# Flat attention: a body's eight gather indices are copied by GpSimd, in place of ScalarE

## The chip, the cores and the metric

The kernel runs on one core of one Trainium2 chip. The metric is the device time of one execution in microseconds; the time before is the median of three runs. The profile is of one further execution.

## What is computed

The program is a chain of graph layers and feed-forward layers over 3125 nodes with 256 features and 103125 edges. The change lies in the first layer, an edge attention with 8 heads of 32, cut here to what matters:

```python
q = (x @ Wq.T).reshape(n, 8, 32) / SCALING
k = (x @ Wk.T).reshape(n, 8, 32)
v = (x @ Wv.T).reshape(n, 8, 32)
attn = einsum('ehd,ehd->eh', k[src], q[dst]) + attn_bias
a = exp(attn - segment_max(attn, dst)[dst])
a = a / segment_sum(a, dst)[dst]
out = segment_sum(v[src] * a[:, :, None], dst)
return out.reshape(n, 256) @ Wo.T
```

Every edge needs the keys and values of its source node, so the rows of a table in memory are gathered by index.

## The kernel before, in words

Nodes are sorted by their number of incoming edges and cut into 25 tiles of 128. Each tile has up to 64 edge slots for each node, worked off in pieces of R = 8 slots. A piece of a tile is a body; a plan, made on VectorE at the start of `attention_phase` (`plan`, L1125 to L1152), lists the bodies one after the other in flat order, with the piece (`piece_of`) and the tile (`tile_of`) of each. In this run there are 116 bodies. Each engine runs the same loop: groups of SETS = 4 bodies, with the four bodies of a group written out. The engines are kept in order by semaphores alone.

- GpSimd first gathers the rows of q (L1044), 25 gathers. Then, for a body in set k, it waits until its indices are there (`index_ready`, L1056) and until the set is free (`released[k]`, L1057), and issues eight indirect DMAs (L1059), each of which fetches one row of 512 numbers (keys and values) for each of the 128 nodes into `got[k]`.
- ScalarE copies a body's eight indices out of `edges`, where they lie nine words apart, into `index[k]` (`find_index`, L1067 to L1069). Where they start follows from a value that it loads into a register (`piece`, L1064). It does so for the first four bodies ahead of the loop, and in the loop for the body four on, behind `stage` (L1071 to L1076), which puts q and the edge bias of the next body in place. It also computes the exponentials (L1090 to L1095) and copies a finished sum out (`copy_sum`, L1079), for which it waits for VectorE's L1182.
- VectorE multiplies keys by q (L1163), sums (L1166), finds the running maximum (L1169), subtracts it (L1171), multiplies the values by the weights (L1174, which also frees the set) and rescales the sum so far (L1180). Ahead of L1180 it waits for ScalarE (`keep_ready`, counted up by L1095) and for TensorE's sum of the body before (`summed`).
- TensorE adds up the eight messages and the rescaled sum with nine matmuls by the identity (L1115).
- SP stores the state of a tile (L1031).

The index of the body four on is copied as soon as ScalarE gets there, while the wait for the free set lies on GpSimd alone.

Of the kernel before, what the change touches and what calls it, by code (L numbers as in the profile page):

```python
# [16 lines left out]
ACT = mybir.ActivationFunctionType  # L17
# [6 lines left out]
TILES = -(-N // P)  # L24
# [669 lines left out]
R = 8  # L694
SETS = 4
SLOTS = 64
MAIN = SLOTS // R
# [227 lines left out]
def rows_at(ap):  # L925
    return bass.IndirectOffsetOnAxis(ap=ap, axis=0)
# [37 lines left out]
def attention_phase(nc, name, a, perm, main_bodies, edges, kv_dram, q_dram, state_dram):  # L964
# [3 lines left out]
    with ExitStack() as ctx:  # L968
# [3 lines left out]
        index = [s.sb(f"index{k}", [P, R], i32) for k in range(SETS)]  # L972
# [17 lines left out]
        piece_of = s.sb("piece_of", [P, ALL_BODIES], i32)  # L990
# [8 lines left out]
        index_ready = s.sem("index_ready")  # L999
        gathered = [s.sem(f"gathered{k}") for k in range(SETS)]  # L1000
        released = [s.sem(f"released{k}") for k in range(SETS)]
# [11 lines left out]
        source = edges[:].rearrange("p t s c -> p (t s) c")  # L1013

        def group_count(eng):
            return eng.value_load(groups[0:1, 0:1], min_val=1, max_val=TILES * MAIN // SETS)

        with nc.Block() as block:

            @block.sync  # L1020
            def _(sp):
                sp.dma_start(ident[:], a["ident"]).then_inc(const_loaded, 16)
                sp.wait_ge(plan_ready, 1)
                with sp.Fori(0, group_count(sp)) as g:
                    for k in range(SETS):
                        b = g * SETS + k
                        t = sp.value_load(tile_of[0:1, bass.ds(b, 1)], min_val=0, max_val=TILES)
                        sp.wait_ge(out_ready, b + 3)

                        sp.wait_ge(stored, 16 * b + 32)  # L1030
                        sp.dma_start(state_dram[bass.ds(t * P, P), :], out[k % 2][:]).then_inc(stored, 16)  # L1031
                sp.wait_ge(stored, group_count(sp) * (16 * SETS) + 32)
                sp.sem_inc(all_stored, 1)

            @block.gpsimd
            def _(pool):
                pool.iota(number[:], [[1, ALL_BODIES]], base=0, channel_multiplier=0, allow_small_or_imprecise_dtypes=True)
                pool.drain().then_inc(number_set, 1)
                for k in range(SETS):
                    pool.sem_inc(released[k], 1)  # L1040
                pool.sem_inc(out_ready, 1)
                pool.sem_inc(stored, 32)
                for k in range(TILES):
                    pool.indirect_dma_start(out=q[:, k, :], out_offset=None, in_=q_dram,  # L1044
                                            in_offset=rows_at(perm[:, k, NODE:NODE + 1])).then_inc(q_loaded, 16)

                def wait_apart(sem, value):


                    pool.wait_ge(sem, value)  # L1050
                    pool.sem_inc(pool_waited, 1)

                wait_apart(plan_ready, 1)
                with pool.Fori(0, group_count(pool)) as g:
                    for k in range(SETS):
                        wait_apart(index_ready, g * SETS + (k + 1))  # L1056
                        wait_apart(released[k], g + 1)  # L1057
                        for r in range(R):
                            pool.indirect_dma_start(out=got[k][:, r, :], out_offset=None, in_=kv_dram,  # L1059
                                                    in_offset=rows_at(index[k][:, r:r + 1])).then_inc(gathered[k], 16)  # L1060

            @block.scalar
            def _(act):
                def piece(b):  # L1064
                    return act.value_load(piece_of[0:1, bass.ds(b, 1)], min_val=0, max_val=TILES * MAIN - 1)

                def find_index(b, k):  # L1067
                    at = piece(b)
                    act.activation(index[k][:], source[:, bass.ds(at * R, R), 0], ACT.Copy).then_inc(index_ready, 1)  # L1069

                def stage(b, v):  # L1071

                    at = piece(b)
                    act.activation(p_q[v][:, 0:F].rearrange("p (a n) -> p a n", a=1), q[:, bass.ds(at // MAIN, 1), :],
                                   ACT.Copy, scale=SCALE)
                    act.activation(prod[v][:, :, :, HD], bias[:, bass.ds(at * R, R), 1:EDGE], ACT.Copy).then_inc(staged, 1)  # L1076

                def copy_sum(v):
                    act.activation(out[v][:, 0:MSG], p_msg[v][:, 0:MSG], ACT.Copy).then_inc(out_ready, 1)  # L1079

                act.wait_ge(plan_ready, 1)
                for k in range(SETS):
                    find_index(k, k)
                act.wait_ge(q_loaded, 16 * TILES)
                stage(0, 0)
                with act.Fori(0, group_count(act)) as g:
                    for k in range(SETS):
                        b, v = g * SETS + k, k % 2
                        act.wait_ge(shifted, b + 1)
                        act.activation(p_weight[v][:, 0:R * HEADS], score[v][:, 0:R, :].rearrange("p r h -> p (r h)"),  # L1090
                                       ACT.Exp).then_inc(weights_ready, 1)

                        act.activation(score[1 - v][:, R, :], peak[v][:], ACT.Identity, bias=first[:, bass.ds(b + 1, 1)])
                        act.activation(keep[v][:], score[v][:, R, :], ACT.Exp)
                        act.activation(msg[v][:, 0:R, :, HD], score[v][:, 0:R, :], ACT.Exp).then_inc(keep_ready, 1)  # L1095
                        act.wait_ge(stored, 16 * b + 16)
                        act.activation(out[v][:, MSG:STATE], peak[v][:], ACT.Copy)
                        stage(b + 1, 1 - v)
                        find_index(b + SETS, k)
                        act.wait_ge(messages_ready, b + 1)  # L1100
                        copy_sum(1 - v)
                act.wait_ge(summed, group_count(act) * SETS + 1)
                copy_sum((SETS - 1) % 2)
# [1036 lines left out]
```

## Time and profile before

| | |
|---|---|
| median of three runs | 6160.84 us (6152.88 to 6163.32) |
| the profiled execution, its own time | 6160.31 us |
| its span in the profile | 6158.8 us |
| busy in the span: TensorE, VectorE, ScalarE, GpSimd | 3907.5, 2619.2, 1354.3, 1087.0 us |
| gathers of the attention loop (L1059) | 928, first at 546.1 us, last at 2082.9 us |

Times in the profile count from the start of the span. The engines are called PE (TensorE; PEld its weight loads), DVE (VectorE), ACT (ScalarE), POOL (GpSimd) and SP (SyncE). An operation's line is that of the kernel's text. In a row of a timeline the brackets hold the idle time of the engine ahead of the operation and what the profile takes to have ended it: "issue" stands for nothing that it shows, "remote" for a signal whose sender it does not know. The ends of matmuls are modelled. Value loads, register work, drains and waits are not counted as busy.

### The profile page before, as it was taken

To read this page: it belongs to the slowest core of one execution; us is meant where nothing else is said; L and a number is where in the kernel's file an instruction comes from. 1 tells how busy PE (TensorE), PEld (TensorE's weight loads), DVE (VectorE), ACT (ScalarE), POOL (GpSimd) and SP (SyncE) were. 2 spreads that over 40 slices of the span, in tenths; PEclk is the share of its full clock that TensorE was granted. 3 is DMA by queue.
4 is the path that set the end of the run, shared out by engine and by line. 5 is a ranking of instruction groups with operands and counts; after the bars stand their busy time and mean duration, and the time that the engine had idled before them with its cause. 6 is when DMAs were issued, how large, how long until landed. Compare 5 with 4: busy or idle time off the path is not lost. (4 is left out here: it accounts for less than half of the span.)

```text
span 6158.8 us, 58554 instructions
## 1 busy us (share of the span) xinstructions
PE 3907.5 (63%) x18927; PEld 3150.0 (51%) x18927; DVE 2619.2 (43%) x3350; ACT 1354.3 (22%) x2799; POOL 1087.0 (18%) x1159
## 2 busy tenths in 40 slices
PE   1041444444444359983777709998389559689999
PEld 1021333333333247762777607776288448567777
DVE  8724555556655431115777622111456420321111
ACT  0000111111111123220344403333055200022222
POOL 0025555555555400011000030000000000000000
PEclk9985676677767669985888858999599779789999
DMA  0034555555555430001333341000254344300000
GB/s 3 11 122 132 149 171 163 174 167 169 166 163 172 126 96 13 17 26 41 128 128 128 164 113 54 16 9 17 60 160 137 106 159 166 107 27 9 9 9 9
DMA packets 296943, 584.35 MB, mean 95 GB/s; under 512 B 76086, under 2 KB 206796, under 8 KB 286764
## 3 DMA queue, kind: packets, MB, share of 16 engines
q0 software_dynamic: 83440, 265.92, 15.0%
q1 hardware_dynamic: 199036, 235.65, 11.3%
q10 hardware_dynamic: 14400, 81.93, 4.0%
q8 instruction: 37, 0.61, 0.0%
q14 instruction: 30, 0.25, 0.0%
HBM read 435.91 MB, written 147.47 MB: 95 GB/s over the span
## 5 line engine op out<-in xcount | busy, mean ns | idle before, releaser
L1115 PE MATMUL gnn_p_msg<-gnn_msg,gnn_ident 128*128 128x264 f32 x2088 | 671.0, 491 | 960.2 <-issue 796.8
L1115 PEld LDWEIGHTS gnn_p_msg<-gnn_msg,gnn_ident 128*128 128x128 f32 x2088 | 508.0, 249 | 1123.1 <-issue 825.9
L1059 POOL DMA_INDIRECT gnn_got<-kv,gnn_index x928 | 879.4, 948 | 658.6 <-DVE gnn_msg L1174 380.0
L663 DVE SCALAR_TENSOR_TENSOR ffn_acc<-ffn_pC,ffn_gates,ffn_acc 128x256 f32<-128x256 f32 x550 | 245.0, 480 | 1249.5 <-PE ffn_pC L547 1249.5
L547 PE MATMUL ffn_pC<-ffn_wc,ffn_h 128*128 128x256 f32 x3000 | 697.1, 391 | 13.0 <-DVE ffn_acc L652 13.0
L517 PE MATMUL ffn_pA<-ffn_all_xT,ffn_wa 128*128 x2400 | 672.2, 436 | 5.6 <-ACT ffn_h L467 5.6
L547 PEld LDWEIGHTS ffn_pC<-ffn_wc,ffn_h 128*128 128x128 f32 x3000 | 590.1, 197 | 106.2 <-DVE ffn_acc L652 20.8
L517 PEld LDWEIGHTS ffn_pA<-ffn_all_xT,ffn_wa 128*128 128x128 f32 x2400 | 460.1, 192 | 199.2 <-issue 10.7
L467 ACT ACTIVATE ffn_h<-ffn_pA,ffn_hb 128x256 f32<-128x256 f32 (+1 forms) x560 | 294.9, 528 | 835.6 <-PE ffn_pA L517 835.5
L1542 PE MATMUL tables_p_pair<-tables_spread,tables_hot 128*128 128x100 f32 x3328 | 408.3, 290 | 5.4 <-DVE tables_hot L1516 5.4
L1542 PEld LDWEIGHTS tables_p_pair<-tables_spread,tables_hot 128*128 128x128 f32 x3328 | 406.1, 206 | 10.6 <-DVE tables_hot L1516 10.6
L517 PE MATMUL ffn_pA<-ffn_h,ffn_wb 128*128 128x384 f32 (+1 forms) x1120 | 315.1, 435 | 6.5 <-ACT ffn_h L467 6.5
L1516 DVE TENSOR_TENSOR tables_hot<-tables_low_c,tables_iota 128x1024 f32<-128x1024 f32 x208 | 253.7, 1225 | 143.6 <-PE tables_p_pair L1542 141.2
L1821 PE MATMUL gnn_p_sum<-gnn_hs,gnn_edge 128*128 x2500 | 288.8, 278 | 36.7 <-DVE gnn_edge L1851 36.5
L1821 PEld LDWEIGHTS gnn_p_sum<-gnn_hs,gnn_edge 128*128 128x128 f32 x2500 | 285.7, 194 | 41.0 <-issue 40.7
L1935 PE MATMUL gnn_p_sum<-gnn_h,gnn_slab 128*128 128x256 f32 x1250 | 272.3, 381 | 34.7 <-DMA gnn_h<-hw 34.7
L1163 DVE TENSOR_TENSOR gnn_prod<-gnn_got,gnn_p_q 128x2048 f32<-128x2048 f32 x116 | 265.4, 2288 | 66.3 <-issue 36.2
L1180 DVE TENSOR_TENSOR gnn_msg<-gnn_p_msg,gnn_keep 128x264 f32<-128x264 f32 x116 | 49.6, 428 | 546.1 <-remote 461.8
L1174 DVE TENSOR_TENSOR gnn_msg<-gnn_got,gnn_p_weight 128x2048 f32<-128x2048 f32 x116 | 265.5, 2289 | 34.1 <-ACT gnn_p_weight L1090 17.1
L1166 DVE TENSOR_REDUCE gnn_score<-gnn_prod 128x64 f32<-128x2112 f32 x116 | 272.9, 2353 | 8.5
L467 ACT ACTIVATE ffn_h<-ffn_pA,ffn_hb,ffn_hs 128x384 f32<-128x384 f32 (+1 forms) x320 | 197.7, 618 | 352.7 <-PE ffn_pA L517 352.7
L1935 PEld LDWEIGHTS gnn_p_sum<-gnn_h,gnn_slab 128*128 128x128 f32 x1250 | 239.0, 191 | 68.0 <-DMA gnn_h<-hw 35.1
(302 smaller groups left out, 3729.0 us busy)
## 6 DMA issues: line engine op xcount, KB each, us to landing
weight_table<-tables_weight_slab SPq DMA_DIRECT2D x13, 3200.0 KB, 9.2
count_table<-tables_count_row SPq DMA_DIRECT2D x13, 3200.0 KB, 10.2
gnn_slab<-weight_table ACTq DMA_DIRECT2D x25, 1600.0 KB
gnn_cell<-count_table ACTq DMA_DIRECT2D x50, 576.0 KB, 3.8
ffn_x<-x SPq DMA_DIRECT2D x30, 640.0 KB
state<-gnn_out SPq DMA_DIRECT2D x116, 136.0 KB
gnn_got<-kv,gnn_index POOLq DMA_INDIRECT x928
gnn_cell<-count_table ACTq DMA_DIRECT2D x25, 448.0 KB, 3.4
```

The costliest lines, as they stand in the source:

```text
L467: act.activation(to[:, m, t0 * P:t1 * P], pA[:, j % 4, 0:(t1 - t0) * P], hidden_act[layer][0], bias=hb[layer][:, e, m:m + 1], scale=scale) ...
L517: last = nc.tensor.matmul(pA[:, j % 4, 0:(t1 - t0) * P], w[:, e, k, m * P:(m + 1) * P], h1[:, k, t0 * P:t1 * P] if layer else all_xT[:, k, ...
L547: last = nc.tensor.matmul(pC[:, t * F:(t + 1) * F], last_h[:, k, t * P:(t + 1) * P], wc[:, e, k, :], start=(k == 0), stop=(k == KC - 1))
L1059: pool.indirect_dma_start(out=got[k][:, r, :], out_offset=None, in_=kv_dram, in_offset=rows_at(index[k][:, r:r + 1])).then_inc(gathered[k] ...
L1115: last = nc.tensor.matmul(p_msg[v][:, 0:MSG], ident[:], msg[v][:, r].rearrange("p h d -> p (h d)"), start=(r == 0), stop=(r == R))
L1163: dve.tensor_tensor(prod[v][:, :, :, 0:HD], keys, over(p_q[v][:, 0:F], wide, "p (a h d) -> p a h d", a=1, h=HEADS), ALU.mult)
L1166: dve.tensor_reduce(score[v][:, 0:R, :].rearrange("p r h -> p (r h)"), prod[v][:].rearrange("p r h d -> p (r h) d"), AX.X, ALU.add)
L1174: dve.tensor_tensor(msg[v][:, 0:R, :, 0:HD], values, over(p_weight[v][:, 0:R * HEADS], wide, "p (r h a) -> p r h a", h=HEADS, a=1), ALU.mu ...
L1516: dve.tensor_tensor(hot[c % 2][:], across_tiles(low_c[:, c * CHUNK:(c + 1) * CHUNK], CHUNK, P), counting(CHUNK, P), ALU.is_equal).then_inc ...
L1542: last = nc.tensor.matmul(at, hot[c % 2][:, r, :], spread[:, c * CHUNK + r, :], start=True, stop=True)
L1821: last = nc.tensor.matmul(p_sum[:, to:to + C], of[:, b * P:(b + 1) * P], rhs.rearrange("p a d -> p (a d)"), start=False, stop=False)
L1935: last = nc.tensor.matmul(p_sum[j % 2][:, 0:F], slab[j % SLABS][:, b, :], h[:, b, :], start=(b == 0), stop=(b == TILES - 1))
```

## The change

`find_index` and its two calls are taken out of ScalarE's program. GpSimd loads the body's piece into a register itself, waits for the free set, copies the eight indices, drains, counts `index_ready` up itself, waits for it, and issues the eight gathers as before.

```diff
                 with pool.Fori(0, group_count(pool)) as g:
                     for k in range(SETS):
+                        at = pool.value_load(piece_of[0:1, bass.ds(g * SETS + k, 1)], min_val=0, max_val=TILES * MAIN - 1)
+                        wait_apart(released[k], g + 1)
+                        pool.tensor_copy(index[k][:], source[:, bass.ds(at * R, R), 0])
+                        pool.drain().then_inc(index_ready, 1)
                         wait_apart(index_ready, g * SETS + (k + 1))
-                        wait_apart(released[k], g + 1)
                         for r in range(R):
...
-                def find_index(b, k):
-                    at = piece(b)
-                    act.activation(index[k][:], source[:, bass.ds(at * R, R), 0], ACT.Copy).then_inc(index_ready, 1)
-
...
                 act.wait_ge(plan_ready, 1)
-                for k in range(SETS):
-                    find_index(k, k)
...
                         stage(b + 1, 1 - v)
-                        find_index(b + SETS, k)
                         act.wait_ge(messages_ready, b + 1)
```

## Rows read from the trace of the kernel before

**Rows 1.** The page's first line.

```profile
span 6158.8 us, 58554 instructions
```

**Rows 2.** The views of single lines, L1059 and L1171: durations, first and last start.

```profile
L1059 POOL DMA_INDIRECT gnn_got<-kv,gnn_index x928: 941/949/964, 546.1 to 2082.9; - x186
...
L1171 DVE TENSOR_TENSOR gnn_score<-gnn_score,gnn_peak x116: 232/234/293, 563.8 to 2104.9; 128x72 f32<-128x72 f32 x116
```

**Rows 3.** Groups by line, 480 to 2200 us: busy us, mean ns, idle us before.

```profile
L1180 DVE TENSOR_TENSOR gnn_msg<-gnn_p_msg,gnn_keep 128x264 f32<-128x264 f32 x116 | 49.6, 428 | 546.1 <-remote 461.8 <-issue 84.3
...
L1069 ACT ACTIVATE gnn_index<-edges 128x8 int32 x120 | 25.9, 215 | 148.9 <-issue 85.6 <-DVEq L1152 63.3
```

**Rows 4.** The waits of the same stretch: total us, times, longest us.

```profile
DVE gnn_msg L1180 <- remote: 461.8, 32, 27.9
...
DVE gnn_msg L1180 <- issue: 84.3, 6, 15.3
```

**Rows 5.** Timeline of VectorE, one round: start us, us, operation, idle before.

```profile
1189.44 0.43 DVE L1180 TENSOR_TENSOR gnn_msg<-gnn_p_msg,gnn_keep 128x264 f32<-128x264 f32 x1 [13.85 <-remote]
...
1195.77 2.29 DVE L1174 TENSOR_TENSOR gnn_msg<-gnn_got,gnn_p_weight 128x2048 f32<-128x2048 f32 x1 [0.29 <-ACT gnn_p_weight L1090]
...
1212.79 2.29 DVE L1174 TENSOR_TENSOR gnn_msg<-gnn_got,gnn_p_weight 128x2048 f32<-128x2048 f32 x1 [0.29 <-issue]
1228.67 0.43 DVE L1180 TENSOR_TENSOR gnn_msg<-gnn_p_msg,gnn_keep 128x264 f32<-128x264 f32 x1 [13.59 <-remote]
```

**Rows 6.** Timelines of TensorE and of ScalarE in the same round.

```profile
1206.99 5.96 PE L1115 MATMUL gnn_p_msg<-gnn_msg,gnn_ident 128*128 128x264 f32 x18 [4.24 <-issue]
...
1212.98 0.30 ACT L1095 ACTIVATE gnn_msg<-gnn_score 128x64 f32<-128x64 f32 x1
```

**Rows 7.** Timeline of GpSimd in the same round: first and last of 24 gathers.

```profile
1198.86 0.94 POOL L1059 DMA_INDIRECT gnn_got<-kv,gnn_index  x1 [10.13 <-DVE gnn_msg L1174]
...
1227.74 0.95 POOL L1059 DMA_INDIRECT gnn_got<-kv,gnn_index  x1 [0.30 <-issue]
```

**Rows 8.** Timelines of three rounds in which GpSimd paused, by engine.

```profile
858.31 0.21 ACT L1069 ACTIVATE gnn_index<-edges 128x8 int32 x1 [4.78 <-issue]
...
859.49 0.95 POOL L1059 DMA_INDIRECT gnn_got<-kv,gnn_index  x1 [2.05 <-issue]
...
865.46 0.43 DVE L1180 TENSOR_TENSOR gnn_msg<-gnn_p_msg,gnn_keep 128x264 f32<-128x264 f32 x1 [11.13 <-issue]
...
1979.09 0.95 POOL L1059 DMA_INDIRECT gnn_got<-kv,gnn_index  x1 [2.11 <-issue]
...
1984.39 0.43 DVE L1180 TENSOR_TENSOR gnn_msg<-gnn_p_msg,gnn_keep 128x264 f32<-128x264 f32 x1 [10.52 <-remote]
...
1655.57 0.95 POOL L1059 DMA_INDIRECT gnn_got<-kv,gnn_index  x1 [0.83 <-issue]
...
1667.06 0.43 DVE L1180 TENSOR_TENSOR gnn_msg<-gnn_p_msg,gnn_keep 128x264 f32<-128x264 f32 x1 [15.44 <-remote]
```

**Rows 9.** Timeline of VectorE: L1180 early, late and in the last body.

```profile
627.66 0.43 DVE L1180 TENSOR_TENSOR gnn_msg<-gnn_p_msg,gnn_keep 128x264 f32<-128x264 f32 x1 [27.91 <-remote]
...
2064.67 0.43 DVE L1180 TENSOR_TENSOR gnn_msg<-gnn_p_msg,gnn_keep 128x264 f32<-128x264 f32 x1 [14.36 <-issue]
...
2107.61 0.43 DVE L1180 TENSOR_TENSOR gnn_msg<-gnn_p_msg,gnn_keep 128x264 f32<-128x264 f32 x1
```

**Rows 10.** Timelines of GpSimd where iotas and gathers follow each other.

```profile
504.56 5.86 POOL L1044 DMA_INDIRECT gnn_q<-q,perm  x1 [1.31 <-issue]
...
2739.95 0.19 POOL L1371 IOTA xt_slot<- 128x64 f32 x1 [0.26 <-issue]
2740.64 0.96 POOL L1375 DMA_INDIRECT xt_source<-in_src,natural  x1 [0.50 <-issue]
...
342.18 0.18 POOL L938 IOTA qkv_edge_slot<- 128x64 f32 x1 [7.85 <-issue]
```

**Rows 11.** Timeline of VectorE beside the first gathers of q.

```profile
503.91 5.67 DVE L1135 TENSOR_TENSOR gnn_past<-gnn_number,gnn_ends 128x5300 bf16<-128x5300 f32 x1
```

## The prediction

> **What bounds the kernel now.** I read the views in this order: the span, the sources that the change touches, the idle time and the waits of VectorE, then timelines of single rounds. The span is 6158.8 us [rows 1]; the profiled execution took 6160.31 us, so 1.5 us lie around it, and it stands 0.5 us under the median of 6160.84. The change touches one stage alone, the flat attention, whose 928 gathers (116 bodies of 8) run from 546.1 to 2082.9 us [rows 2]. About 0.2% of 6161 us, 12 us, is what a measurement of this kernel can tell from no change.
>
> In that stage the reader should look at VectorE first. From the start of one L1174 to the one two bodies on, 1195.77 to 1212.79, are 17.02 us [rows 5], so 8.51 us a body, with hardly a gap. But it does not go on like that. L1180 stood idle for 546.1 us in total [rows 3], in 38 waits: 32 of together 461.8 us, whose releaser the profile calls remote, and 6 of together 84.3 us that it puts to issue [rows 4]. They come in every third body. From the stall's end at 627.66 to that at 2064.67 there are 36 rounds of three bodies [rows 9], so a round takes 1437.0 / 36 = 39.9 us: 25.5 us of work and 14.4 us of stall. In the round of [rows 5] L1174 ends at 1215.08 and L1180 starts at 1228.67. L1180 waits for two things, and by the rows both were long done: TensorE's 18 passes of the body before ended about 1212.95, and ScalarE's L1095 ended at 1213.28 [rows 6]. So the signal came some 13 us later than any row explains.
>
> GpSimd is the engine that runs in just that time. Its 24 gathers of the round go from 1198.86 to 1228.69, one every 1.25 us, with 10.13 us of idle time ahead of them [rows 7]. Among the last bodies, when no gather is left, L1180 at 2107.61 has no idle time before it [rows 9]. I read this as: the stall needs gathers beside it, and GpSimd itself is not short of time; of 39.9 us it uses 29.8.
>
> **The change, part by part.** (1) It removes 120 copies of 215 ns from ScalarE, 25.9 us busy and 148.9 us idle before them [rows 3], each with a value load and register work ahead of it. VectorE does not wait for them: what follows on ScalarE is L1079, which waits for VectorE's L1180. So I cost the removal at 0; that wait is its cover, and were it gone, 0.2 us a body would be gained.
>
> (2) It adds to GpSimd, in each of 116 bodies, the value load, the copy behind the wait for the free set, a drain, and a wait for its own signal. No DMA is added, and SP's queue and the order of the gathers stay. The value load and its register work run in the sequencer while the previous eight gathers are still queued, and cost 0; without that cover they would add to the seam, as would a longer copy. The copy cannot start before the previous body's last gather has ended, with the 0.30 us gap that lies between gathers [rows 7]; for its length I take the 128x64 iota of 0.19 us, which writes more elements than the copy's 8 [rows 10]. From a signal to the first gather behind a wait I take L1174's end, 1195.77 + 2.29 = 1198.06, to the gather at 1198.86: 0.80 us [rows 5, 7]. A seam is then 0.30 + 0.19 + 0.80 = 1.29 us in place of 0.30, so 1.0 us more. Lower bound: a gap of 0.26, the iota of 0.19 and the 0.50 us before the gather behind it [rows 10], 0.95 in place of 0.30, so 0.65 more. Upper bound: the 1.31 us that stood between an iota, a drain and six signals, and a gather [rows 10], with the same 0.30 and 0.19: 1.80, so 1.5 more. I take 1.0, since 0.80 is a row of this very loop; a gain is excluded here, as GpSimd only gets work. A body of gathers goes from 10.03 to 11.0 us, a round's burst from 29.8 to 32.8 us.
>
> (3) Who waits for that? Behind GpSimd's new wait only its own eight gathers are queued. They fill a set that VectorE reads four bodies later, more than a round of 39.9 us after the set came free, and a burst of 33 us is issued well within that. The 10.13 us of idle time takes the 3.0 us. Direct cost in the steady rounds: 0; without that cover, 3.0 us a round.
>
> (4) The first four copies move from ScalarE, where they lay beside the gathers of q, to behind these. VectorE's first body waits for its gather, and the second is still paced by GpSimd: 2 x 1.0 = 2 us, bounds 1 to 3.
>
> (5) The copy reads SBUF beside VectorE. The trace shows that this can block: the first gather of q took 5.86 us [rows 10], about as long as VectorE's L1135 beside it, 5.67 us [rows 11]. The Trainium skill (SBUF — State Buffer, "SBUF: two separate sides") says that a VectorE operation with two SBUF inputs and a GpSimd operation that reads SBUF shut each other out for a whole instruction; the trace agrees in that 5.86. In the loop the one VectorE operation with two inputs in SBUF is L1171, 234 ns at the median and 293 at most beside the gathers [rows 2], so it lost 0.06 us at worst. I cost this at 0. If VectorE lost a whole copy in every body, 116 x 0.19 = 22 us would be added. By the rule at its worst the sum would be those 22 us higher, by the row it is as below.
>
> (6) The stall. This term decides, and only indirect rows show it. In two rounds GpSimd paused in the middle of the burst, in one of them visibly because ScalarE's index copy came late, with 4.78 us idle before it: 2.05 us ahead of 859.49 and 2.11 us ahead of 1979.09, so 1.8 more than the usual 0.30. There the stall was 11.13 and 10.52 us long [rows 8]; the mean of all 38 is 14.4, and 14.0 without the 27.91 of the start [rows 9]. So it was 3.2 us shorter: spacing out gathers may shorten it by 1.8 us for each us. In another round the pause was 0.83 us and the stall 15.44 us, no gain [rows 8]. The change puts 3.0 us of pauses into each burst, worth between 0 and 3.0 x 1.8 = 5.4 us. A seam of 1.29 us lies nearer to the 0.83 than to the 2.05, so I take a third, 1.8 us a round. It also takes off ScalarE the very work that came 4.78 us late there; I add nothing for that. That the stall grows instead is the second rival.
>
> Sum: 36 x -1.8 = -65, and +2 for the start: -63 us. On the profiled 6160.3 that is 6097, on the median 6098.
>
> **The rivals.** *Nothing moves.* The stall keeps its length and the seams hide in GpSimd's idle time: +2 us, 6163. For it: the 10.13 us of idle time, and the pause that gained nothing. Against: two shorter stalls.
>
> *The stall ends when the burst ends* (the slower side). In the round shown the last gather ends at 1228.69 and the stall at 1228.67 [rows 5, 7]. If the late signal waits for GpSimd to get through its queue, all that the burst grows by is paid at L1180: 36 x 3.0 + 2 = +110, 6271; with the bounds 0.65 and 1.5 of a seam 6233 and 6325. It decides from the first us on. Against: in the two rounds with pauses the burst ended later than usual and the stall sooner.
>
> *The copy makes GpSimd the bound.* Before the iota of L938 GpSimd stood idle 7.85 us for nothing that the profile shows [rows 10]. If changing between copy and gathers cost that twice a body, a body of gathers would take 10.0 + 15.7 + 1.0 = 26.7 us against the 13.3 of a third of a round, 116 x 13.4 = +1554, 7715. It decides from 3.3 us a seam on. Against: at L1371 and L1375 a gather follows an iota after 0.50 us and takes 0.96 us [rows 10]. The Trainium skill (GPSIMD Engine Reference, "Instruction dispatch") has a freshly loaded GpSimd routine pay a code load of about 6 us on its first call; the 7.85 us could be one such.
>
> *The stall shrinks in full proportion:* 36 x -5.4 + 2 = -192, 5969. VectorE's 25.5 us and GpSimd's 33 us a round both stay under the 34.5 us that this gives.
>
> **How the numbers follow.** Shorter stalls 0.50, of it 0.10 near the full proportion; nothing moves, or too little to be told, 0.20; the stall follows the burst 0.24, the port 0.03, GpSimd the bound 0.03: slower 0.30. The likeliest case alone spans 5969 to 6148. The range takes in nearly all of it and most of the case on the other side, 5985 to 6280; about 0.06 lie under it and 0.11 over it.
>
> **What would show it.** Right: L1180's idle total falls from 546 to about 480 us in about as many waits, bursts last some 33 us, seams on GpSimd are 1.0 to 1.8 us, and the idle time ahead of a burst shrinks. If the seams are there and the total is still near 546, nothing moved. If it grows by about 3 us a round and stalls end with the last gather, the slower rival holds. If L1163 starts to wait for gathers, GpSimd has become the bound. The forecast is also wrong if ScalarE's copies did delay VectorE: then the gaps before L1174 or L1163 change.

## The result and the profile after

The changed kernel takes 6243.8 us, the median of 6 runs (6236.22 to 6252.5), against 6159.75 us for the kernel before, the median of 6 runs beside them. The ratio is 1.0135, with a 95% interval of 1.0119 to 1.015: 84 us slower, where 63 us faster were forecast. The time lies inside the forecast range of 5985 to 6280 us, on the side that the range took in for the slower rivals. The profiled execution took 6246.23 us, of it 6244.7 us span.

First the groups by line of the stage, 480 to 2300 us, of the changed kernel (busy us, mean ns, then the idle time before them and what ended it). The gathers are now L1062, the copy L1058, the drain L1059; VectorE's L1163, L1174 and L1180 are now L1159, L1170 and L1176.

```profile
span 6244.7 us, 58709 instructions
...
L1062 POOL DMA_INDIRECT gnn_got<-kv,gnn_index x928 | 882.2, 951 | 728.0 <-POOLq L1059 480.4 <-issue 247.5
...
L1159 DVE TENSOR_TENSOR gnn_prod<-gnn_got,gnn_p_q 128x2048 f32<-128x2048 f32 x116 | 265.4, 2288 | 700.0 <-DMA gnn_got<-kv,gnn_index 700.0
L1176 DVE TENSOR_TENSOR gnn_msg<-gnn_p_msg,gnn_keep 128x264 f32<-128x264 f32 x116 | 49.3, 425 | 0.0
...
L1058 POOL COPY gnn_index<-edges 128x8 int32 x116 | 23.4, 201 | 0.5
```

L1176 is the answer to L1180 in [rows 3]: its 546.1 us of idle time are all gone. In their place L1159, the first operation of a body on VectorE, waits 700.0 us for gathers. For one wait of 14.4 us in every third body there is now one in each of the 116 bodies:

```profile
DVE gnn_prod L1159 <- DMA gnn_got<-kv,gnn_index: 700.0, 116, 33.5
POOL gnn_got L1062 <- POOLq L1059: 480.4, 116, 4.7
```

(The waits of the stage: total us, times, longest us.) The second row says why: GpSimd's gathers stood 480.4 us behind L1059, the drain, 4.14 us for each body. The timeline of GpSimd over one seam, which answers to [rows 7]:

```profile
1204.55 0.95 POOL L1062 DMA_INDIRECT gnn_got<-kv,gnn_index  x1 [0.30 <-issue]
1205.51 0.20 POOL L1058 COPY gnn_index<-edges 128x8 int32 x1
1209.83 0.97 POOL L1062 DMA_INDIRECT gnn_got<-kv,gnn_index  x1 [4.12 <-POOLq L1059]
```

From the last gather's end to the next body's first gather are 4.33 us, where 0.30 lay before and 1.29 were forecast. The copy itself has the length that was forecast. Eight gathers at 1.25 us and 4.04 us more at the seam (4.14 + 0.20 - 0.30) make 14.04 us a body, and the line's own view has that:

```profile
L1062 POOL DMA_INDIRECT gnn_got<-kv,gnn_index x928: 942/949/978, 549.3 to 2178.5; - x186
```

1629.2 us for 115.9 bodies is 14.06 us a body; before it was 1536.8 us [rows 2], 13.26 a body. The stage's gathers take 92.4 us longer, its start is 3.2 us later, and what lies behind the last gather is 9.7 us shorter (VectorE is no longer bodies behind: its last L1176 starts 12.2 us after the last gather, L1180 started 24.8 us after it), together the 85.9 us between the spans. VectorE's timeline shows the new round, one body long, against three bodies in [rows 5]:

```profile
1194.57 2.29 DVE L1159 TENSOR_TENSOR gnn_prod<-gnn_got,gnn_p_q 128x2048 f32<-128x2048 f32 x1 [5.72 <-DMA gnn_got<-kv,gnn_index]
...
1202.45 0.42 DVE L1176 TENSOR_TENSOR gnn_msg<-gnn_p_msg,gnn_keep 128x264 f32<-128x264 f32 x1
1208.63 2.29 DVE L1159 TENSOR_TENSOR gnn_prod<-gnn_got,gnn_p_q 128x2048 f32<-128x2048 f32 x1 [5.76 <-DMA gnn_got<-kv,gnn_index]
```

8.3 us of work, then 5.7 us of waiting for gathers. GpSimd has become the bound of the stage.

What does the drain wait for? The engines and the transfers in half microseconds behind the same last gather (length of the stretch, busy us of PE, PEld, DVE, ACT and POOL with counts, granted clock, DMA share, GB/s):

```profile
1205.00:1205.50 0.50, 0.50 (x3) 0.39 (x2) 0.00 (x0) 0.00 (x0) 0.50 (x1) 0.50 0.70 209
...
1206.50:1207.00 0.50, 0.50 (x3) 0.36 (x3) 0.00 (x0) 0.00 (x0) 0.00 (x0) 0.64 1.01 305
1207.00:1207.50 0.50, 0.50 (x4) 0.43 (x3) 0.00 (x0) 0.00 (x0) 0.00 (x0) 1.00 0.61 246
1207.50:1208.00 0.50, 0.50 (x4) 0.43 (x3) 0.00 (x0) 0.00 (x0) 0.00 (x0) 1.00 0.15 57
...
1208.50:1209.00 0.50, 0.50 (x3) 0.19 (x1) 0.37 (x1) 0.00 (x0) 0.00 (x0) 1.00 0.00 0
```

The last gather's span ends at 1205.50, but its data move until about 1208.2. The next gather starts 1.6 us after that. It is the same at all 115 seams of this execution: by the trace's records of transfers on the gathers' queue, a body's first gather starts 1.56 to 1.74 us after the last transfer of the body before has ended, while the seam itself is anything from 3.82 to 4.95 us long. So the wait follows the transfers, and is no fixed price. A gather's span on GpSimd ends before its data have moved.

### The profile page after: what moved, and what is told of

Same layout as the page of the kernel before. It is cut to its first block and busy times, and to the rows that moved or that the text cites. A ratio compares the mean times of both kernels' runs of the same rounds, so it can differ in the third digit from the quotient of the medians.

```text
span 6244.7 us, 58709 instructions
## 1 busy us (share of the span) xinstructions
PE 3994.5 (64%) x18927; PEld 3210.7 (51%) x18927; DVE 2614.7 (42%) x3350; ACT 1328.4 (21%) x2679; POOL 1114.2 (18%) x1275
## 3 DMA queue, kind: packets, MB, share of 16 engines
q1 hardware_dynamic: 199036, 235.65, 11.2%
## 5 line engine op out<-in xcount | busy, mean ns | idle before, releaser
L1111 PE MATMUL gnn_p_msg<-gnn_msg,gnn_ident 128*128 128x264 f32 x2088 | 751.4, 537 | 965.8 <-DVEq L1178 939.0
L1111 PEld LDWEIGHTS gnn_p_msg<-gnn_msg,gnn_ident 128*128 128x128 f32 x2088 | 564.8, 277 | 1152.3 <-DVEq L1178 985.5
L1062 POOL DMA_INDIRECT gnn_got<-kv,gnn_index x928 | 882.2, 951 | 728.0 <-POOLq L1059 480.4
L517 PEld LDWEIGHTS ffn_pA<-ffn_all_xT,ffn_wa 128*128 128x128 f32 x2400 | 459.4, 192 | 199.1 <-issue 10.8
L1159 DVE TENSOR_TENSOR gnn_prod<-gnn_got,gnn_p_q 128x2048 f32<-128x2048 f32 x116 | 265.4, 2288 | 700.0 <-DMA gnn_got<-kv,gnn_index 700.0
L1087 ACT ACTIVATE gnn_p_weight<-gnn_score 128x64 f32<-128x64 f32 x116 | 26.4, 228 | 1216.8 <-DVE gnn_score L1167 1216.8
L1170 DVE TENSOR_TENSOR gnn_msg<-gnn_got,gnn_p_weight 128x2048 f32<-128x2048 f32 x116 | 265.5, 2289 | 34.1 <-ACT gnn_p_weight L1087 30.0
```

The source lines that it names most:

```text
L517: last = nc.tensor.matmul(pA[:, j % 4, 0:(t1 - t0) * P], w[:, e, k, m * P:(m + 1) * P], h1[:, k, t0 * P:t1 * P] if layer else all_xT[:, k, ...
L1111: last = nc.tensor.matmul(p_msg[v][:, 0:MSG], ident[:], msg[v][:, r].rearrange("p h d -> p (h d)"), start=(r == 0), stop=(r == R))
L1159: dve.tensor_tensor(prod[v][:, :, :, 0:HD], keys, over(p_q[v][:, 0:F], wide, "p (a h d) -> p a h d", a=1, h=HEADS), ALU.mult)
L1170: dve.tensor_tensor(msg[v][:, 0:R, :, 0:HD], values, over(p_weight[v][:, 0:R * HEADS], wide, "p (r h a) -> p r h a", h=HEADS, a=1), ALU.mu ...
```

## The experiments

All times are medians, ratios are to the kernel before on the same chip. "GpSimd needs" is worked out from a kernel's own rows: eight gathers of 1.25 us, with the seam's filler, copy or drain in place of one gap of 0.30 us. "Takes" is the distance from the first to the last start of VectorE's product line (L1163 or what answers to it), divided by 115; "stalls" is the idle time before the line that answers to L1180.

| kernel | us | ratio (95%) | GpSimd needs, us a body | takes, us a body | stalls, us |
|---|---|---|---|---|---|
| before | 6159.75 to 6169.68 | 1 | 10.0 | 13.40 | 546.1 |
| no_drain | 6156.21 | 0.9982 (0.9968 to 0.9996) | 10.7 | 13.38 | 541.8 |
| space_1us | 6220.1 | 1.0089 (1.007 to 1.0108) | 10.8 | 13.64 | 570.9 |
| alternate_2us | 6189.27 | 1.0044 (1.0025 to 1.0063) | 10.8 | 13.80 | 590.5 |
| spread_1us | 6089.93 | 0.9874 (0.9855 to 0.9893) | 11.2 | 12.74 | 460.7 |
| space_15us | 6051.92 | 0.982 (0.9803 to 0.9837) | 11.3 | 12.34 | 421.2 |
| space_17us | 5987.28 | 0.9704 (0.969 to 0.9718) | 11.5 | 11.87 | 351.3 |
| copy_and_space | 5975.77 | 0.9686 (0.9672 to 0.97) | 11.6 | 11.71 | 0.0 |
| space_2us | 5972.66 | 0.9689 (0.9674 to 0.9704) | 11.7 | 11.71 | 0.0 |
| drain_half | 6013.33 | 0.9746 (0.9732 to 0.9759) | 12.0 | 12.05 | 108.5 |
| spread_2us | 6067.15 | 0.9837 (0.9824 to 0.985) | 12.6 | 12.54 | 0.0 |
| drain_only | 6198.45 | 1.0053 (1.0039 to 1.0067) | 13.7 | 13.66 | 0.0 |
| the changed kernel | 6243.8 | 1.0135 (1.0119 to 1.015) | 14.0 | 14.10 | 0.0 |
| drain_twice | 6249.48 | 1.0132 (1.0117 to 1.0148) | 14.1 | 14.13 | 0.0 |

**Is it the drain or the copy?** Three kernels tell this. *no_drain* is the changed kernel without the drain; the copy signals itself:

```diff
-                        pool.tensor_copy(index[k][:], source[:, bass.ds(at * R, R), 0])
-                        pool.drain().then_inc(index_ready, 1)
+                        pool.tensor_copy(index[k][:], source[:, bass.ds(at * R, R), 0]).then_inc(index_ready, 1)
```

> The changed kernel, with the copy itself signalling the indices ready and no drain behind it. Theory 1, the drain is what costs (it holds GpSimd's queue until work of the eight gathers before it is over that the profile does not show): the wait ahead of a body's first gather falls from 4.1 us to 0.8 to 1.3 us, the body from 14.1 to some 11.2 us of GpSimd work, VectorE's waits for gathers in the product line (700 us in the window of the large unit) go, and the time is 6163 us or less: 6060 to 6160 if gathers spaced by 1 us still shorten the output stalls. Rival 2, the copy, its signal or the next gather's start behind another kind of GpSimd work is what costs: the seam stays at about 4 us and the time at 6230 to 6250 us.

Its timeline of GpSimd at a dense seam:

```profile
1201.42 0.95 POOL L1061 DMA_INDIRECT gnn_got<-kv,gnn_index  x1 [0.30 <-issue]
1202.37 0.20 POOL L1058 COPY gnn_index<-edges 128x8 int32 x1
1203.37 0.97 POOL L1061 DMA_INDIRECT gnn_got<-kv,gnn_index  x1 [0.81 <-POOL gnn_index L1058]
```

The seam is 1.01 us, VectorE waits for gathers only twice in the stage (33.1 us in total), and the time is that of the kernel before, 8 us under it. Theory 1 holds. But the stalls are back with it, 541.8 us, and that part of the forecast, less stalling at a seam of 1 us, gave next to nothing.

*drain_only* is the kernel before, with ScalarE copying, and a drain behind the two waits of a body:

```diff
                         wait_apart(released[k], g + 1)
+                        pool.drain()
```

> The kernel before (ScalarE copies the indices), with a GpSimd drain ahead of each body's eight gathers and nothing else. Theory 1, the drain costs: a seam of 3.5 to 4 us without any copy on GpSimd, VectorE waits for gathers in every body, the output stalls are gone, 6200 to 6245 us. Rival 2, the copy costs: the seam grows by under 0.5 us and the time is 6140 to 6165 us.

Its groups by line:

```profile
L1060 POOL DMA_INDIRECT gnn_got<-kv,gnn_index x928 | 876.9, 945 | 707.2 <-issue 707.2
...
L1164 DVE TENSOR_TENSOR gnn_prod<-gnn_got,gnn_p_q 128x2048 f32<-128x2048 f32 x116 | 265.4, 2288 | 649.6 <-DMA gnn_got<-kv,gnn_index 649.6
L1181 DVE TENSOR_TENSOR gnn_msg<-gnn_p_msg,gnn_keep 128x264 f32<-128x264 f32 x116 | 49.4, 426 | 0.0
```

Without any copy on GpSimd the picture is that of the changed kernel: no stalls, VectorE waiting for gathers in every body. Of the 707.2 us, the 812 gaps inside the bodies, 0.30 us and a little more each, make 247; the other 460 are 3.96 us a seam. Here too the next gather starts a steady 1.36 to 1.48 us after the last transfer has ended, at 115 seams of 3.62 to 4.20 us. The changed kernel's 4.34 less 3.96 leaves 0.38 us a body for the copy and its wait, 44 us for 116 bodies; the two medians differ by 45 (by the ratios, each to the kernel before on its own chip, by some 50).

*drain_twice* puts a second drain right behind the first of the changed kernel.

```diff
-                        pool.drain().then_inc(index_ready, 1)
+                        pool.drain()
+                        pool.drain().then_inc(index_ready, 1)
```

> The changed kernel, with a second drain directly behind the first. Theory 1a, the drain waits for work of the eight gathers that the profile does not show: the second finds nothing to wait for, adds under 0.4 us a body, and the time is 6240 to 6280 us. Theory 1b, each drain costs its 3.2 us whatever was before it: the seam is some 7.4 us, the body 17.3 us, and the time 6550 to 6650 us.

The waits of the stage on GpSimd:

```profile
POOL gnn_got L1063 <- POOLq L1060: 487.5, 116, 4.7
```

487.5 - 480.4 us is 0.06 us for each second drain. A drain has hardly a price of its own here: the first one waits for something, and the second finds it done.

**Does spacing the gathers shorten the stalls?** Here the kernel before gets a memset of a scratch tile on GpSimd ahead of each body's eight gathers; the memset counts up a semaphore of its own, and nothing else changes. *space_1us* fills 1024 floats in each partition, the others 1536, 1792 and 2048 numbers of two bytes:

```diff
                         wait_apart(released[k], g + 1)
+                        wait_apart(filled, g * SETS + (k + 1))
+                        pool.memset(filler[:], 0.0).then_inc(filled, 1)
```

> The kernel before, with a memset of about 1 us on GpSimd ahead of each body's eight gathers, no drain. Theory of the spacing (dense gathers lengthen the output stalls): the stalls of the output line fall from 546 us in the window to 300 to 480 us and the time is 6050 to 6140 us, which is what the prediction forecast for a seam of this size. Rival, the stalls do not depend on the spacing: 546 us and 6155 to 6170 us. Rival, a stall ends when its burst of gathers ends: longer stalls and about 6270 us.

> The same with a memset of about 2 us. Theory of the spacing: GpSimd needs about 12.1 us a body, still under the 13.3 us a body of the kernel before, so no wait for gathers appears, the stalls fall further, to 0 to 300 us in the window, and the time is 5980 to 6060 us. Rival, the stalls do not depend on it: 6155 to 6170 us. Rival, the stall ends with the burst: about 6380 us.

The two gave opposite signs, and all three theories fell for the first: 6220.1 us (its profiled execution, 6188.83, is the fastest of its runs). Its waits, beside [rows 4]:

```profile
DVE gnn_msg L1185 <- remote: 563.8, 56, 27.2
```

Each stall is shorter, 10.1 us in the mean where 14.4 were, but there are 56 where 38 were (and one more, of 6.9 us, that the profile puts to issue). Nor does a stall need its burst to end. In the kernel before, 34 of the 38 stalls end where GpSimd pauses for more than 4.5 us between two gathers, or less than 1 us ahead of such a pause; in *space_1us* it is 23 of 57, and the others end while the gathers follow each other, like this one:

```profile
900.07 0.95 POOL L1064 DMA_INDIRECT gnn_got<-kv,gnn_index  x1 [0.30 <-issue]
901.04 0.43 DVE L1185 TENSOR_TENSOR gnn_msg<-gnn_p_msg,gnn_keep 128x264 f32<-128x264 f32 x1 [8.50 <-remote]
901.32 0.95 POOL L1064 DMA_INDIRECT gnn_got<-kv,gnn_index  x1 [0.30 <-issue]
```

*space_2us* is 192 us faster than the kernel before, a little under the range of its first theory, with this in the groups by line:

```profile
L1064 POOL DMA_INDIRECT gnn_got<-kv,gnn_index x928 | 880.9, 949 | 266.6 <-issue 247.6 <-POOL gnn_filler L1062 19.0
...
L1168 DVE TENSOR_TENSOR gnn_prod<-gnn_got,gnn_p_q 128x2048 f32<-128x2048 f32 x116 | 265.4, 2288 | 423.0 <-DMA gnn_got<-kv,gnn_index 423.0
L1062 POOL MEMSET gnn_filler<- 128x2048 bf16 x116 | 211.6, 1824 | 0.0
L1185 DVE TENSOR_TENSOR gnn_msg<-gnn_p_msg,gnn_keep 128x264 f32<-128x264 f32 x116 | 49.4, 426 | 0.0
```

The memset and the gathers never wait for VectorE. VectorE waits for gathers instead, 423.0 us, which I had not expected, since I compared 11.7 with the 13.3 us a body of before, and not with the 8.5 us that VectorE needs without stalls. So it is no shortening of stalls bit by bit: GpSimd sets the pace at 11.7 us a body, and no stall comes.

**The rate, or a pause?** *spread_2us* puts a memset of 400 numbers ahead of each gather in place of one ahead of eight, so that no long pause is left; *alternate_2us* puts the memset of 2048 ahead of every second body only.

```diff
                         for r in range(R):
+                            pool.memset(filler[:, r * 400:(r + 1) * 400], 0.0).then_inc(filled, 1)
```

```diff
+                        if k % 2 == 0:
+                            wait_apart(filled, g * (SETS // 2) + (k // 2 + 1))
+                            pool.memset(filler[:], 0.0).then_inc(filled, 1)
```

> The kernel before, with a memset of about 0.36 us ahead of each of the eight gathers, so that GpSimd spends the same 11.7 us a body as with one memset of 1.82 us, but never leaves more than about 0.5 us between two gathers. Theory of the rate (what counts is that GpSimd is no faster than VectorE, so that no burst of gathers runs ahead): stalls gone, 5960 to 6000 us. Theory of the pause (what counts is one uninterrupted stretch without gathers, in which the late signal of TensorE gets through): stalls stay, at 400 us or more in the window, and the time is 6150 us or more.

> The kernel before, with the memset of 1.82 us ahead of every second body only; GpSimd then needs about 10.9 us a body on average. Theory of the pause: one such pause in 22 us lets the signal through, stalls of under 5 us, and the time is 5900 to 6030 us. Theory of the rate: bursts run ahead again, stalls of 400 us or more in the window, 6120 to 6220 us like the kernel with a memset of 0.97 us in each body (11.1 us a body).

The small memset took 0.45 us and not 0.36, so GpSimd needed 12.6 us a body, and the time is longer than forecast by that. The verdict rests on the stalls: L1185 has no idle time (0.0 in the table) though the gap between two gathers is 0.61 us at the median and 1.01 us at most. *alternate_2us*, with its long pauses but only 10.8 us a body, has 590.5 us of stalls. The theory of the pause fell. The theory of the rate stands as a rule: evenly paced, GpSimd at 11.7 us a body or more leaves no stalls. The reason that it gives does not fit, as VectorE needs only 8.5 us a body without stalls, and so GpSimd was the slower of the two at 10.0 us already; its gathers get ahead only while VectorE stalls. (10.8 is also what *space_1us* needs by its rows, not the 11.1 in the expectation.)

**Where is the edge?** *space_15us* and *space_17us* go between, *spread_1us* (200 numbers ahead of each gather) asks whether even spacing helps.

> The kernel before, with a memset of about 1.37 us ahead of each body's gathers: 11.3 us a body, between 0.97 us (many stalls) and 1.82 us (none). If GpSimd still sets the body's time and no stall comes, 5920 to 5950 us (5972.66 less 0.45 us for each of 212 bodies in part of which it is hidden); if stalls come back, 6050 to 6220 us.

> The kernel before with a memset of 1.61 us a body, 11.5 us a body, between 11.3 us (410 us of stalls) and 11.7 us (none). If there is an edge and it lies below 11.5 us: no stalls, 5950 us. If it lies above, or if there is none: some stalls, 5980 to 6040 us.

> A memset of about 0.27 us ahead of each gather, 11.1 us a body like the kernel with one memset of 0.97 us (564 us of stalls, 6220 us), but with the gathers spaced evenly. If only the mean rate counts: 500 us of stalls or more and 6150 to 6230 us. If even spacing helps at the same rate: under 300 us of stalls and under 6080 us.

(The 212 bodies in the first should be 116, from which its lower bound comes.) Both kernels with one memset still have stalls, ever shorter ones: 51 of 8.0 us put to remote at 11.3 us a body, 75 of 4.6 us at 11.5. There is no sharp edge: the stage's time falls steadily from 13.6 us a body to 11.7, while GpSimd's need rises from 10.8 to 11.7, and from there on both are the same. *spread_1us* is between its two forecasts, 460.7 us and 6089.93 us, and lies on the same slope at its 11.2 us; it doesn't tell even spacing from the rate. Below 11 us the rate is not all: *no_drain* and *space_1us* need 10.7 and 10.8 us, and their medians are 64 us apart.

**The change without its fault.** *drain_half* copies two bodies' indices ahead of one drain. *copy_and_space* is *no_drain* with a memset of 1792 numbers between the copy and the wait for its signal.

```diff
+                        if k % 2 == 0:
+                            for j in (k, k + 1):
+                                at = pool.value_load(piece_of[0:1, bass.ds(g * SETS + j, 1)], min_val=0, max_val=TILES * MAIN - 1)
+                                wait_apart(released[j], g + 1)
+                                pool.tensor_copy(index[j][:], source[:, bass.ds(at * R, R), 0])
+                            pool.drain().then_inc(index_ready, 1)
+                            wait_apart(index_ready, g * (SETS // 2) + (k // 2 + 1))
```

> The changed kernel with one drain for two bodies: both index copies, one drain, then sixteen gathers; the seam then falls in every second body, (2 x 10.0 + 4.2) / 2 = 12.1 us a body. Theory of the rate (no stalls once GpSimd needs 11.7 us a body or more on average): no stalls, 6000 to 6060 us. Theory that each body's gathers need a pause of their own: stalls of over 300 us in the window, over 6120 us.

> The changed kernel without the drain, and with a memset of about 1.6 us between the copy and the wait for its signal. If the copy costs GpSimd only its own 0.2 us once its signal is covered, the body is 0.20 + 1.60 + 0.17 + 9.70 = 11.7 us as with the memset of 1.82 us alone, no stalls, 5960 to 5990 us. If a copy behind gathers costs more than that (a start-up behind it, an effect on VectorE), a longer seam and over 6010 us.

*drain_half* took the 6013.33 us of the theory of the rate, though it still has 57 short stalls of 2.3 us at most, in the first of each two bodies. In *copy_and_space* the wait for the copy's signal lies under the memset, as its timeline shows:

```profile
1203.76 0.20 POOL L1061 COPY gnn_index<-edges 128x8 int32 x1
1203.90 1.60 POOL L1063 MEMSET gnn_filler<- 128x1792 bf16 x1
1205.67 0.98 POOL L1066 DMA_INDIRECT gnn_got<-kv,gnn_index  x1 [0.17 <-issue]
```

5975.77 us is level with *space_2us*: moving the copy to GpSimd neither costs nor gains anything once the drain is gone. Both are faster than the kernel before and the changed kernel: *copy_and_space* by 3.1% and by 4.3% (5975.77 / 6243.8, on different chips).

## Why the prediction was wrong

The step that failed first is the size of the seam in (2): 1.0 us more was forecast, bounds 0.65 and 1.5; 4.04 were measured. Two of its three pieces were right: 0.19 for the copy (0.20), and 0.80 from a signal to the first gather (0.81 in *no_drain*, whose seam is 1.01 us where 1.29 were priced). The 0.30 us ahead of the copy wasn't there. The drain had no piece of its own, and in the row behind the upper bound, the iota, drain and six signals of [rows 10], no gather stood ahead of the drain. Behind eight gathers it waits. That its wait ends with the gathers' transfers is read from the seams (the next gather 1.56 to 1.74 us after the last transfer, at all 115 of them); which of GpSimd's parts is held, no run separated. The Trainium skill (GPSIMD Engine Reference, "4. When to use GPSIMD") has GpSimd itself generate the descriptors of the DMAs issued through it; no run here tells that work from the data's landing.

A reading underneath failed with it: that GpSimd is not short of time. Its 10.13 us of idle time a round are there only beside VectorE's stalls; by the prediction's own rows GpSimd takes 10.03 us a body and VectorE 8.51 without them.

With the measured seam the third rival follows by its own arithmetic: it decided from 3.3 us on, 4.04 were there, and 116 x (14.04 - 13.3) is +86, so 6246 on 6160, against 6243.8 measured. That it comes so close is in part luck: the gathers took 92.4 us longer, the start 3.2, and 9.7 us came back at the end. And 3.3 us is where the changed kernel becomes slower than the kernel before, not where GpSimd becomes the bound: *copy_and_space* has it as the bound, without stalls, at 1.6 us more a body, and is faster. It had a chance of 0.03, because I tied it to one price, code loading, and not to every way in which the seam could pass 3.3 us. The sign named for it, waits of L1163 for gathers, is what came.

Step (6) failed too, behind the first. *no_drain* has nearly the forecast seam, and it is 8 us faster, not 63: "nothing moves" would have come nearest. The two rounds of [rows 8] show shorter stalls after a pause, and in the spaced kernels single stalls did become shorter. But I multiplied that by 36 rounds, as if their number were fixed: in *no_drain* the stalls came 55 times at 9.9 us in place of 38 times at 14.4. The direction was right only for wider seams: at 10.7 and 10.8 us a body the stalls are 541.8 to 590.5 us in total, about as many as before or more; from 11.2 us on they are fewer, and from 11.6 on there are none but the 108.5 us of *drain_half*, where every second body has no seam.

The rival by which a stall ends with its burst gave 6271 with 6233 at its lower bound, so the measured time lies within its bounds, but by another way: the changed kernel has no stall at all. It would have made *space_2us* slower, and that was 3.1% faster. 6220.1 for *space_1us* lies on that rival's side, but there 34 of 57 stalls end in the middle of the gathers, and in *space_15us* all 52.

The other steps: (1) held, as far as *no_drain* and *copy_and_space* show no loss or gain from ScalarE's side. (3), hidden in 10.13 us of idle time, failed with the seam: three seams of 4.04 us are 12.1 us. (4) put 1.0 us on each of the first two bodies, 2 in all with bounds of 1 and 3; the first gather alone came 3.2 us later. (5) held: L1167 (before L1171) takes 233 ns in the mean beside the copies, so no blocking shows there.

What stays open is why TensorE's signal comes late beside gathers when GpSimd needs 11.5 us a body or less, and beside the sixteen gathers of *drain_half*. The runs show when it happens, not by which path, nor whether gathers that are ahead of VectorE cause a stall or follow from it.

## What to carry to other kernels

A drain behind DMAs that its own engine issued was not a small instruction here: it cost what was still under way. So signal from the instruction that has to be done, or give such a drain the price of the transfers' tail. When an edit adds work to an engine that is not the bound, work out the point from which it becomes the bound, and weigh that rival by every cost in the edit that no row of this engine's own loop shows. And a producer that runs ahead is not always harmless: where waits on a third engine appear only beside its bursts, try pacing it before trying to shorten anything.

## What was not expected of the hardware

Slowing GpSimd down by 17%, from 10.0 to 11.7 us a body, with work that does nothing, made the whole kernel 3.1% faster. Below that need the stage got slower the faster GpSimd could go, down to 10.8: 11.71 us a body at 11.7, 12.34 at 11.3, 13.64 at 10.8; at 10.0, in the kernel before, it was 13.40. During a stall of the kernel before, nothing but GpSimd and the transfers is at work:

```profile
1219.00:1222.00 3.00, 0.00 (x0) 0.00 (x0) 0.00 (x0) 0.00 (x0) 2.39 (x3) 0.50 0.72 219
```

(Length of the stretch, busy us of PE, PEld, DVE, ACT and POOL, granted clock, DMA share and GB/s.) The transfers move 219 GB/s there, no less than in *space_2us* at full pace (217 GB/s at 1219.00 to 1222.00 us), so the data do not come more slowly in this stall.
